# Projections of the first two couples in banks of their own, and layer 0's last exponential issued after the gelus

**Profiler page.** The page is one execution under the profiler, slowest core; times in us unless marked ns, Lnnn a source line. Parts: engine busy times, 40 slices in busy tenths (PEclk is TensorE's granted clock), DMA queues, the critical chain, the costliest instruction groups (busy, mean ns, idle before and its releaser), DMA issues.

```text
span 1039.8 us, 17482 instructions
## 1 busy us (share of the span) xinstructions
PE 987.6 (95%) x6771; PEld 580.9 (56%) x6771; DVE 643.9 (62%) x1306; ACT 582.1 (56%) x878; POOL 613.2 (59%) x522
## 2 busy tenths in 40 slices
PE   8899898899999999999999999999999999999978
PEld 5555545545466655556545665554655566555546
DVE  4866661467656585666766558577586655856352
ACT  3465635355766456654576645766457664665422
POOL 5224232166676577695767666769576666675621
PEclk9999999989999999999999999999999999999999
DMA  3240101000022000011001200000000000000000
GB/s 92 71 117 17 54 13 42 0 2 1 1 72 72 1 1 2 1 42 41 1 1 40 72 1 1 1 1 1 2 1 1 32 1 2 2 1 11 1 1 11
DMA packets 14082, 21.42 MB, mean 21 GB/s; under 512 B 1840, under 2 KB 11664, under 8 KB 13328
## 3 DMA queue, kind: packets, MB, share of 16 engines
q1 hardware_dynamic: 12848, 19.77, 6.3%
q10 hardware_dynamic: 1056, 0.52, 0.2%
q0 software_dynamic: 96, 0.00, 0.0%
HBM read 17.67 MB, written 0.52 MB: 17 GB/s over the span
## 4 chain that ended last, share of the span: by engine, by line
PE 68%; DVE 18%; ACT 6%; issue 3%; POOL 3%; DMA 1%; SPq 0%; POOLq 0%; ACTq 0%; DVEq 0%
PE ps L1978 12%; PE ps L1961 11%; DVE mcol L1300 4%; PE ps L1937 4%; PE ps L1633 4%; PE ps L1894 3%; PE ps L1923 3%; PE ps L1769 2%; PE ps L1732 2%; PE ps L1501 2%; PE ps L1489 2%; PE ps L1736 2%; PE ps L1464 2%; PE ps L1997 2%; ACT xhat L668 2%
## 5 line engine op out<-in xcount | busy, mean ns | idle before, releaser
L1300 DVE TENSOR_REDUCE mcol<-ps 128x2 f32<-128x1024 f32 x192 | 232.7, 1212 | 137.1 <-PE ps L1937 135.9
L922 ACT ACTIVATE room<-ps 128x1024 f32<-128x1024 f32 x192 | 196.6, 1024 | 204.5 <-PE ps L1961 106.2
L585 POOL TENSOR_TENSOR Psum<-Psum,room 128x1024 f32<-128x1024 f32 x94 | 223.4, 2376 | 29.7 <-ACT room L922 26.5
L1978 PE MATMUL ps<-room,V 128*32 128x512 f32 x1536 | 193.3, 598 | 0.0
L581 POOL TENSOR_TENSOR Psum<-room 128x1024 f32<-128x1024 f32 x48 | 114.0, 2375 | 131.9 <-PE ps L1997 103.7
L1961 PE MATMUL ps<-QK,KD 64*128 64x512 f32 x576 | 101.0, 428 | 4.0 <-ACT room L922 3.8
L1961 PE MATMUL ps<-QK 64*128 64x512 f32 x576 | 103.5, 409 | 0.0
L1937 PE MATMUL ps<-QK 64*128 64x512 f32 x384 | 83.6, 429 | 6.9 <-DVE mcol L1300 6.6
L1978 PEld LDWEIGHTS ps<-room,V 128*32 128x32 f32 x1536 | 40.2, 109 | 70.0 <-issue 61.1
L1961 PEld LDWEIGHTS ps<-QK 64*128 64x128 f32 x576 | 50.8, 185 | 38.5 <-issue 29.4
L707 ACT ACTIVATE room<-ps 128x1024 f32<-128x1024 f32 (+2 forms) x48 | 42.4, 883 | 52.5 <-PE ps L1489 52.4
(11 more groups left out here) (244 smaller groups left out, 1928.5 us busy)
## 6 DMA issues: line engine op xcount, KB each, us to landing
wraw<-in_w_attn SPq DMA_DIRECT2D x3, 1024.0 KB, 5.9
wx<-in_w_cross SPq DMA_DIRECT2D x3, 1024.0 KB, 7.8
room<-in_w_attn SPq DMA_DIRECT2D x3, 1024.0 KB, 5.7
wc<-in_w_ctx SPq DMA_DIRECT2D x3, 768.0 KB, 5.9
wf<-in_w_ff SPq DMA_DIRECT2D x3, 768.0 KB, 5.7
QK<-hTl SPq DMA_DIRECT2D x32, 64.0 KB, 2.0
wqk<-in_w_qk SPq DMA_DIRECT2D x8, 129.0 KB, 2.3
wf<-in_w SPq DMA_DIRECT2D x1, 768.0 KB, 7.1
```

The source lines that it names most:

```text
L585: ins = pool.tensor_tensor(Psum[:, :, :], Psum[:, :, :], Pt[:, c % 2, s, :, :], ALU.add)
L922: act.activation(Pt[:, c % 2, s, :, :], ps[:, S0:S0 + 2, :], ACT.Exp, scale=SCALE).then_inc(s_exp, 1)
L1300: dve.tensor_reduce(mcol[:, :, t], ps[:, M0:M0 + 2, :], X, ALU.max, negate=True).then_inc(d_max, 1)
L1978: mm = pe.matmul(ps[own, O_BANK, :], V[:, c % 2, s, own], Pt[:, c % 2, s, j // 2, :], start=s == 0, stop=s == TB - 1)
```

**Starting point.**

- median of three runs: 1037.31 us
- the profiled execution, its span: 1041.56 us, 1039.8 us
- PE busy: 987.6 us (95%)
- DVE, ACT, POOL busy: 643.9, 582.1, 613.2 us
- PE's share of the chain that ended last: 68%

**Reference program.**

```python
h = _ln(x, g1, be1)
x = _attn(h, h, Wq1, Wk1, Wv1, Wo1, bo1) + x
h = _ln(x, g2, be2)
x = _attn(h, context, Wq2, Wk2, Wv2, Wo2, bo2) + x
h = _ln(x, g3, be3)
y = h @ Wp + bp
a, gate = (y[..., :FF_HID], y[..., FF_HID:])
x = a * jax.nn.gelu(gate, approximate=False) @ W2 + b2 + x
```

**Change tried.** Couple 0's query projection goes to bank S0 and couple 1's key projection to bank S0 + 1, and both follow couple 0's key projection at once on TensorE. Couple 0's values move ahead of its first row maxima, of the 33 matmuls of ones behind the layer norm 22 are left, and ScalarE and VectorE take the copies and differences in another order. In layer 0, ScalarE computes the first batch's four gelus ahead of the last unit's last exponential, and TensorE multiplies them by the second MLP weight ahead of the last weighted sum. The ScalarE instruction that loaded the exponential's table by hand is dropped.

```diff
+        def k_bank(c):
+            return S0 + 1 if c == 1 else X_BANK
+
+        def q_bank(c):
+            return S0 if c == 0 else X_BANK
...
 (ScalarE; k_out, q_out, k_rest, q_rest and project now use k_bank and q_bank)
             for u in range(UNITS0):
                 for k in range(STEPS0):
+                    if (u, k) == (UNITS0 - 1, STEPS0 - 1):
+                        fill0.upto(18)
                     exps0(u, k)
...
-            fill0.upto(18)
             sums_out0(UNITS0 - 1)
-            act.activation(act_pad[:, :], mhalf[:, 0:1], ACT.Exp)
             fill0.rest()
             ahead = Filler(tail(-1), fold_context(0))
             k_out(0)
+            q_out(0)
             ahead.upto(1)
-            q_out(0)
-            key_steps_hi(0)
             k_out(1)
             q_out(1)
             v_out(0)
+            key_steps_hi(0)
...
 (VectorE)
             k_rest(0)
+            maxima(0, 0)
             q_rest(0)
-            maxima(0, 0)
+            maxima(0, 1)
             k_rest(1)
-            maxima(0, 1)
+            maxima(0, 2)
             q_rest(1)
-            maxima(0, 2)
             maxima(0, 3)
...
 (TensorE)
             def k_proj(c):
...
+                if c >= 2:
+                    pe.wait_ge(q_lo, c)
+                project(c, 1, k_bank(c)).then_inc(k_ready, 1)
+
+            def q_proj(c):
                 if c == 1:
-                    pe.wait_ge(q_lo, 1)
+                    pe.wait_ge(k_cut, 1)
                 elif c >= 2:
-                    pe.wait_ge(q_lo, c)
-                project(c, 1).then_inc(k_ready, 1)
-
-            def q_proj(c):
-                pe.wait_ge(k_cut, c + 1)
+                    pe.wait_ge(k_cut, c + 1)
...
             def scores(c, s):
                 if s == 0:
-                    pe.wait_ge(k_cut, c + 1)
+                    pe.wait_ge(k_cut, max(c + 1, 2))
...
+            fill0.upto(18)
             weighted0(UNITS0 - 1, TB - 1)
-            fill0.upto(18)
             turn_sums0(UNITS0 - 1)
             fill0.rest()
             ahead = Filler(tail(-1), fold_context(0))
             pe.wait_ge(setup_done, 4)
             idle_ones(S0, 10)
             k_proj(0)
+            q_proj(0)
+            k_proj(1)
             ahead.upto(1)
-            idle_ones(S0, 3)
-            q_proj(0)
+            values(0)
+            row_max(0, 0)
+            q_proj(1)
+            row_max(0, 1)
             ahead.upto(2)
-            idle_ones(S0, 5)
-            row_max(0, 0)
-            k_proj(1)
-            row_max(0, 1)
-            idle_ones(S0, 4)
-            q_proj(1)
             row_max(0, 2)
-            idle_ones(S0, 3)
-            values(0)
+            idle_ones(F1, 4)
             row_max(0, 3)
-            idle_ones(S0, 5)
+            idle_ones(F1, 5)
             turn_max(0)
-            idle_ones(S0, 3)
+            idle_ones(F1, 3)
             row_max(1, 0)
```

More of the change, by code:

```diff
@@ L901, in k_out @@
                     act.wait_ge(kd_lo, c - 1)
-                act.activation(K_step[:, c % 2, :], ps[:, X_BANK, 0:T - 128], ACT.Copy)
-                act.activation(QK[:, c % RING, KHI, :], ps[:, X_BANK, :], ACT.Copy).then_inc(k_hi, 1)
+                act.activation(K_step[:, c % 2, :], ps[:, k_bank(c), 0:T - 128], ACT.Copy)
+                act.activation(QK[:, c % RING, KHI, :], ps[:, k_bank(c), :], ACT.Copy).then_inc(k_hi, 1)
             def key_steps_hi(c):
@@ L910, in q_out @@
                 act.wait_ge(q_ready, c + 1)
-                act.activation(QK[:, c % RING, QHI, :], ps[:, X_BANK, :], ACT.Copy).then_inc(q_hi, 1)
+                act.activation(QK[:, c % RING, QHI, :], ps[:, q_bank(c), :], ACT.Copy).then_inc(q_hi, 1)
             def v_out(c):
@@ L1288, in k_rest @@
                 dve.wait_ge(k_hi, c + 1)
-                dve.tensor_tensor(QK[:, c % RING, KLO, 0:128], ps[:, X_BANK, 0:128],
+                dve.tensor_tensor(QK[:, c % RING, KLO, 0:128], ps[:, k_bank(c), 0:128],
                                   QK[:, c % RING, KHI, 0:128].bitcast(f32), ALU.subtract)
-                dve.tensor_tensor(K_step[:, c % 2, :], ps[:, X_BANK, 128:T], K_step[:, c % 2, :], ALU.subtract).then_inc(k_cut, 1)
+                dve.tensor_tensor(K_step[:, c % 2, :], ps[:, k_bank(c), 128:T], K_step[:, c % 2, :], ALU.subtract).then_inc(k_cut, 1)
             def q_rest(c):
                 dve.wait_ge(q_hi, c + 1)
-                dve.tensor_tensor(QK[:, c % RING, QLO, :], ps[:, X_BANK, :], QK[:, c % RING, QHI, :].bitcast(f32),
+                dve.tensor_tensor(QK[:, c % RING, QLO, :], ps[:, q_bank(c), :], QK[:, c % RING, QHI, :].bitcast(f32),
                                   ALU.subtract).then_inc(q_lo, 1)
@@ L1889, in fold_context, with project @@
                     mm.then_inc(u_ready, 1)
-            def project(c, n):
+            def project(c, n, bank):
                 g, i = c // PAIRS, c % PAIRS
                 cols, own = cols_of(batch_of(g)), slice(n * C, (n + 1) * C)
-                pe.matmul(ps[:, X_BANK, :], Wh[:, i, own], hTh[:, cols], start=True, stop=False)
-                pe.matmul(ps[:, X_BANK, :], Wl[:, i, own], hTh[:, cols], start=False, stop=False)
-                return pe.matmul(ps[:, X_BANK, :], Wh[:, i, own], hTl[:, cols], start=False, stop=True)
+                pe.matmul(ps[:, bank, :], Wh[:, i, own], hTh[:, cols], start=True, stop=False)
+                pe.matmul(ps[:, bank, :], Wl[:, i, own], hTh[:, cols], start=False, stop=False)
+                return pe.matmul(ps[:, bank, :], Wh[:, i, own], hTl[:, cols], start=False, stop=True)
             def k_proj(c):
@@ L1901, in k_proj @@
                 pe.wait_ge(ln_lo, g + 1)
+                if c >= 2:
+                    pe.wait_ge(q_lo, c)
+                project(c, 1, k_bank(c)).then_inc(k_ready, 1)
+            def q_proj(c):
                 if c == 1:
-                    pe.wait_ge(q_lo, 1)
+                    pe.wait_ge(k_cut, 1)
                 elif c >= 2:
-                    pe.wait_ge(q_lo, c)
-                project(c, 1).then_inc(k_ready, 1)
-            def q_proj(c):
-                pe.wait_ge(k_cut, c + 1)
+                    pe.wait_ge(k_cut, c + 1)
                 if c >= 3:
                     pe.wait_ge(l_turned, c - 2)
-                project(c, 0).then_inc(q_ready, 1)
+                project(c, 0, q_bank(c)).then_inc(q_ready, 1)
             def values(c):
```

**After the run.** Change in run time: -0.49%.

With the change the kernel takes 1034.98 us (median of 13 runs, 1032.46 to 1037.28); the kernel before took 1040.29 us in 13 runs (1036.12 to 1043.51), the three that the prediction started from among them. The ratio is 0.9951, with a 95% interval of 0.9933 to 0.9968: 5.1 us of 1040.29, with 3.3 to 7.0 inside the interval. The forecast gain was about 4.3 us.

What follows compares the result with a forecast made beforehand. No engine was taken as full: one chain through TensorE, ScalarE, VectorE and GpSimd bounds the changed stretch. Gains of 1.2, 2.2 and 0.9 us, together 4.3, reaching the end nearly whole, gave 1033.2 us, range 1029.5 to 1037.5.

Steps and rivals of the forecast that it cites:

- layer 0's: Layer 0's end: ones end near 185.4 us instead of 186.1, so the transposes begin about 1.2 us earlier.
- that of the rounds of row maxima: From couple 0's first row maximum to its first exponential: small subtractions fit gaps between reductions, saving about 0.9 us.
- The second MLP product would start 2.1 us sooner: Layer 0's end, first batch: with gelus first, TensorE starts this product near 175.1 us instead of 177.23.
- The first row maximum would come 2.2 us sooner: First projection to first row maximum: separate banks let projections follow one another, 3.7 us instead of 5.85.
- The gain would reach the end: Loop over couples: TensorE nearly full, so the earlier start, 4.3 us together, reaches the end nearly whole.
- With 11 ones fewer, some 16 us more at half clock: Changed stretch and loop's start: half clock would cost 8 us, giving 1041 us; chance of slower 0.05.

**Why the prediction was right, and where its sum was short.**

The main cause of the measured outcome: the chain between layer 0's first MLP product for batch 0 and the first couple's first exponential became 5.23 us shorter, 31.76 us for 36.99, all of it at full clock, and that is the 5.1 us (3.3 to 7.0) by which the kernel became faster. Stretches at half clock are not the cause: the mean granted clock was 0.992 for either kernel (29 runs before, 13 after), and at the same granted clock the change gained 5.2 us (4.7 to 5.7). With the gelus moved alone the chain was 1.66 us shorter and the kernel took 0.9974 of its time (0.9953 to 0.9995); with the projections' banks, order and ones changed alone the chain was 3.50 us shorter and the ratio 0.9967 (0.9945 to 0.9989). At the same granted clock these two halves gained 1.7 us (1.2 to 2.1) and 3.6 us (3.1 to 4.1).

The forecast gain of 4.3 us had the right mechanisms and was 0.9 short in size, in two of its three terms: layer 0's, and that of the rounds of row maxima. That the predicted time, 1033.2 us, came within 1.8 us of the 1034.98 measured is in part luck. It started from a median of three runs, 1037.31 us, that lay 3.0 below the 1040.29 of 13 runs, and the short gain made up for part of that. The gain of 0.49%, with an interval from 0.32 to 0.67%, lies so near 0.5% that the runs don't tell on which side of it the change stands.

- **The second MLP product would start 2.1 us sooner.** It did by 2.19 us, with the gelus ahead of the last exponential: ScalarE's load of the gelu table is over by the time the first gelu has its data, and three of the four gelus lie under TensorE's first product. The table switch itself shows in full in either order: 1.31 us from the end of the exponential (175.18) to the first gelu (176.49) before, and 1.31 from the last gelu (173.05) to the exponential (174.36) after. The Trainium skill, "ScalarE: Activation LUTs", section "What ACT_TABLE_LOAD costs", gives 1.283 us for the load, and about 2.66 us for a switch with its drain. Both traces show the load at 1.28 us, but not the drain: here a switch takes the 1.31 us measured.
- **Only 1.2 us of that would survive, as the 20 unchanged matmuls of ones would now end last.** They did end last, but 1.64 us survived: this term was 0.4 too small. The forecast end of the ones, 185.4 us, less their 4.84, is a start 10.1 us behind the first product; they started 9.92 behind it, so the sums ahead of them were done 0.2 us sooner than thought. And the prediction let the transposes begin at the listed end of the ones' row, or just behind it; in the trace they start 4.67 us behind its start, 0.17 before that end, which is a modelled one. With 16 ones instead of 20 the transposes came 0.55 us earlier still, 0.06 us behind the normalised rows that they wait for: the ones had held them.
- **The first row maximum would come 2.2 us sooner.** It did by 2.25 us (3.60 us behind the first projection, 5.85 before). In one bank, the second projection had to wait until ScalarE and VectorE had read the first: it started 2.89 us behind it, and 0.77 us with a bank of its own. The Trainium skill, "PSUM — Partial Sum Buffer", section "Summary: rules for kernel authors", has the rule to target a different bank with a matmul while PSUM is read. The trace agrees: the third projection (188.34 to 189.19) ran while ScalarE copied out of the first one's bank (187.83 to 188.81). With the ones alone taken out and one bank kept, the second projection stayed 2.90 us behind the first, and the row maximum came 1.17 us sooner, so the ones in front of it were about half of this term. How the other half divides between banks and order is open, as they were not tried apart.
- **The four rounds of row maxima would save 0.9 us.** They saved 1.29, 0.4 more. Between the first and the last reduction lay 6.77 us before and 5.46 after; a saving of 0.9 would have left them 1.96 us apart on average. They came 1.82 us apart, which is the shortest spacing in the kernel before. A query subtraction of 0.68 us runs from 192.14 to 192.82, in the time in which TensorE makes the next round, and the next reduction starts as it ends. Before, two rounds had taken 2.58 and 2.37 us.
- **The gain would reach the end.** It did: where no half-clock stretch intervened, the lead over the kernel before held within 0.07 us for hundreds of microseconds. The table loads stayed 28 in number, and the matmuls that use couple 0's value weights (189.47) had no idle time ahead of them, so the weights were there in time.
- **With 11 ones fewer, some 16 us more at half clock were the strongest way to a slower end.** They did not come. Behind the first couple's exponential the profile after has 10.2 us at half clock and the one before 13.7, and over the runs the granted clock did not fall (0.992 in both). TensorE was busy 3.56 of 6 us at the loop's start, and the next 6 us were at full clock, where the kernel before had fallen to half. With only the projections' part of the change it fell there again, so one execution with a fall and one without don't show an effect of the ones. The half-clock time went with up to 2.3 us between single profiles behind the first couple's exponential, and the two profiles were already 1.83 us apart ahead of the change, where the kernel before had one such stretch more. How much of the 1.83 that stretch cost is open: with 16 ones instead of 20 the trace has no such stretch there, and its first product starts at 168.92, not before the 168.62 of the whole change. So two spans 8.0 us apart don't measure the change.

**What to carry to other kernels.**

Where one chain crosses several engines, look for what stands in an engine's queue in front of the chain's next link though it isn't needed yet, and move it into a time in which the chain is elsewhere: a table switch under a matmul, a subtraction under the next round of matmuls, a copy behind instead of between. Giving a bank to each of the first projections let the second start 0.77 instead of 2.89 us behind the first; the new order of copies and subtractions came with it, and what either is worth alone was not measured. Recount the fillers when the chain is shortened: twenty matmuls that just fitted a wait then end last. And compare two profiles by a distance between two events around the change; a difference of spans also holds stretches at half clock that lie elsewhere.

**What the runs showed of the hardware.**

Stretches at half clock came at different places in six profiles of nearly the same program: 6.8, 10.2 or 13.7 us of them behind the first couple's exponential. The time of that part went with them, 830.1 to 832.4 us, about 0.3 us for each microsecond at half clock. In the loop a single one of 3.4 us cost more: the lead over the kernel before fell by about 1.6 us at each of the two stretches at 302 and 565 us. What TensorE did ahead of them doesn't tell them apart. In the kernel before it was busy 0.94 of the 3 us from 210 to 213, and the clock fell; at the same place with the change, 203 to 206, it was busy 0.94 of 3 us as well, and the clock stayed; at 302 and 565 us the rows show it busy throughout, and the clock fell. The kernel with only the projections' part of the change issues the same instructions as the whole change from couple 0's first projection on, and there the clock fell at the loop's start too. The Trainium skill, "TensorE: Matmul & The Clock Gate", section "Part 1: The HAM clock gate", says that the number of matmuls at the lower clock at a kernel's start differs between runs of the same kernel. What these runs show of one kernel is the mean granted clock: the kernel before had 0.987 to 0.997 over 29 runs, and 1044.9 us on average at the one end and 1036.3 at the other.
